# A chunked attention + feed-forward kernel: memory kept in PSUM, layer norm split and moved, second half of the feed-forward matmuls and of the compose stage moved

**Profiler page.** How to read it: one execution, slowest core, us unless ns; L and a number is a source line. 1 busy time by engine, 2 the same in 40 slices (tenths; PEclk the granted TensorE clock), 3 DMA queues, 4 the chain that set the end, 5 groups by cost and what they waited for, 6 DMA issues and landing times.

```text
span 1662.1 us, 14574 instructions; the slowest of 8 cores (1657.0 to 1662.1 us)
## 1 busy us (share of the span) xinstructions
PE 757.1 (46%) x5125; PEld 420.4 (25%) x5125; DVE 632.4 (38%) x1119; ACT 386.7 (23%) x924; POOL 238.0 (14%) x129
## 2 busy tenths in 40 slices
PE   0000335455444546454555446464555454464644
PEld 0000213232322324232323223231323132232312
DVE  0000244344453443343444534444434535344441
ACT  0111212222232312222222223122222223222222
POOL 1101000101111111102011111102011111111023
PEclk9999957766676868677666768676767767686767
DMA  9455100010101000010101010000101010100001
GB/s 177 103 124 126 26 1 27 1 53 0 53 1 53 0 27 26 0 53 1 52 0 53 1 53 1 26 27 1 52 1 53 0 52 1 52 1 1 27 1 51
DMA packets 18121, 56.49 MB, mean 34 GB/s; under 512 B 1217, under 2 KB 5249, under 8 KB 18050
## 3 DMA queue, kind: packets, MB, share of 16 engines
q0 software_dynamic: 8000, 20.97, 6.1%
q1 hardware_dynamic: 10050, 34.59, 5.8%
HBM read 41.98 MB, written 16.78 MB: 35 GB/s over the span
## 4 chain that ended last, share of the span: by engine, by line
PE 39%; DVE 25%; ACT 11%; DMA 9%; DVEq 6%; issue 6%; ACTq 3%; POOL 1%; POOLq 0%
PE pb L124 12%; PE pb L485 7%; PE pb L369 5%; DVE pT_sb L634 5%; ACT e_bf L318 5%; DVE negm L606 4%; PE pb L378 3%; PE pb L388 3%; DMA stage<-th 3%; ACTq L322 3%; DVEq L648 2%; DVE attT_bf L671 2%; DMA stage<-thn 2%; DMA stage<-phn 2%; ACT xnT_sb L297 2%
## 5 line engine op out<-in xcount | busy, mean ns | idle before, releaser
L246 POOL TENSOR_TENSOR stage<-fscr 128x1024 f32<-128x1024 bf16 x32 | 77.5, 2422 | 1224.8 <-ACT fscr L139 770.5
L358 PE MATMUL pb<-ident_sb,xn_bf 128*128 128x128 bf16 x256 | 29.8, 309 | 317.7 <-DVE xn_bf L550 173.3
L318 ACT ACTIVATE e_bf<-pb,negms 128x256 bf16<-128x256 f32 x256 | 117.2, 483 | 196.8 <-DVE negms L611 196.8
L124 PE MATMUL pb<-cos_r,xnT_sb 128*128 128x512 bf16 x512 | 149.9, 458 | 25.6 <-DVE out_sb L686 25.6
L139 ACT ACTIVATE fscr<-pb 128x512 bf16<-128x512 f32 x128 | 74.7, 597 | 370.1 <-PE pb L124 361.4
L634 DVE CAST pT_sb<-pb 128x512 bf16<-128x512 f32 x128 | 79.5, 684 | 205.7 <-PE pb L425 205.7
L124 PE MATMUL pb<-sin_r,xnT_sb 128*128 128x512 bf16 x512 | 134.2, 423 | 48.7 <-ACT fscr L139 48.7
L485 PE MATMUL pb<-wo_r,attT_bf 128*128 128x512 bf16 x256 | 113.7, 624 | 71.8 <-DVE attT_bf L671 71.8
L476 PE MATMUL pb<-ident_sb,amn_bf 128*128 128x128 bf16 x128 | 18.7, 300 | 204.3 <-DVE amn_bf L662 204.3
L358 PEld LDWEIGHTS pb<-ident_sb,xn_bf 128*128 128x128 bf16 x256 | 26.0, 143 | 318.6 <-issue 318.6
L369 PE MATMUL pb<-xnT_sb,wq_b 128*128 128x256 bf16 x512 | 84.8, 345 | 38.1 <-ACT xnT_sb L297 38.1
(11 more groups left out here) (89 smaller groups left out, 1133.4 us busy)
## 6 DMA issues: line engine op xcount, KB each, us to landing
x_sb<-x SPq DMA_DIRECT2D x16, 1024.0 KB, 4.9
y<-out_sb SPq DMA_DIRECT2D x16, 1024.0 KB, 4.1
stage<-th POOLq DMA_DIRECT2D x4, 1024.0 KB, 5.9
stage<-thn POOLq DMA_DIRECT2D x4, 1024.0 KB, 9.1
stage<-ph POOLq DMA_DIRECT2D x4, 1024.0 KB, 5.4
stage<-phn POOLq DMA_DIRECT2D x4, 1024.0 KB, 8.4
wq_b<-wq POOLq DMA_DIRECT2D x1, 1024.0 KB, 16.1
wk_b<-wk POOLq DMA_DIRECT2D x1, 1024.0 KB, 21.8
```

Of the source, the lines that this page charges most:

```text
L124: li = t_.matmul(pb[6 + half][:, :], xnT_sb[:, ppf + 256 * dt + 128 * u: ppf + 256 * dt + 128 * u + 128], w_s[:, 1024 * dt + 512 * half: 1 ...
L246: g.tensor_mul(stage[:, 0:1024], fscr[:, 0:1024], fscr[:, 0:1024])
L318: sc.activation(e1_bf[:, 2048 * u + 256 * c2: 2048 * u + 256 * c2 + 256], sl, AF.Exp, bias=negms[:, c:c + 1], scale=0.125, accum_out=den[: ...
L358: li = t_.matmul(pb[xmap[dt // 2]][:, 128 * (2 * (dt % 2) + u): 128 * (2 * (dt % 2) + u) + 128], xn_bf[:, 1024 * u + 128 * dt: 1024 * u + ...
```

**Starting point.**

| | before |
|---|---|
| time, median of 3 runs | 1664.73 us (1663.79 to 1687.62) |
| the profiled execution's own time, and its span | 1663.81 us, 1662.1 us |
| busy: PE, PE weight load, DVE, ACT, POOL | 757.1, 420.4, 632.4, 386.7, 238.0 us |
| first transposes of `xn` begin | 181.4 us |
| one chunk, transposes of `xn` (L358) to the next chunk's, 900.58 to 992.74 | 92.2 us |
| PE busy and granted clock in Q, K, V and K's transpose, 904.8 to 917.0 | 12.20 us, 0.87 |
| PE busy and granted clock at the end of the chunk, 981.4 to 992.4 | 1.75 us, 0.50 |
| DVE busy at the end of the chunk, same stretch | 9.03 us |
| memory matmuls at the end of the chunk (L505, L513), first start to last end | 981.28 to 983.14 us |
| normalisation L550 x2; magnitude adds L159 x2 in the same stretch | 1.54; 2.35 us |
| chain of waits, shares of the span | PE 39%, DVE 25%, ACT 11%, DMA 9%, DVEq 6%, issue 6%, ACTq 3% |

**Computes.**

```python
# attention, scanned over 16 chunks of L = 256 rows, 8 heads of 64
q, k, v = xn @ Wq, xn @ Wk, xn @ Wv
def step(carry, inp):
    mem, z = carry
    sq = elu(q_s) + 1.0
    att_mem = sq @ mem / (sq @ z)
    sk = elu(k_s) + 1.0
    mem = mem + sk.T @ v_s            # per head, 64 x 64
    z = z + sk.sum(over the chunk)
    att_dot = softmax(q_s @ k_s.T / 8)
    att = gate * att_mem + (1.0 - gate) * (att_dot @ v_s)
    return (mem, z), att
attn = outs @ Wo
# feed-forward
real = xn @ cos(theta + theta_noise)
imag = xn @ sin(phi + phi_noise)
y = x + attn + sqrt(real**2 + imag**2)
```

**Modification.** Bank use: `pb[0]` and `pb[1]` hold the memory sums through all 16 chunks (accumulated in PSUM); Q, K, V, transposes and compose use only `pb[2]` to `pb[5]`, and `pb[6]`, `pb[7]` hold only feed-forward results. The SBUF sum (`mem32`, `z32`) is gone, and `memz_bf` is copied from PSUM in mid-chunk. The layer norm of chunk t+1 is split in two: statistics during softmax(0) of chunk t, `ln_chain` on ACT after softmax(0), normalisation after the probability copies of u = 1. The copies to `xnT_sb` and `kT_bf` go from ACT to DVE. PE's order becomes scores(0), ffn(0), probsT(0), scores(1), ffn(1), probsT(1), compose(0), compose(1), memory matmuls. The scaling of the probabilities is eight `tensor_scalar_mul` of 256 columns in place of one `tensor_tensor` of 2048.

```diff
-        def ffn_mms(t_, tf, u, r1wait):
+        def ffn_mms(t_, tf, u):
             ppf = 2048 * (tf % 2)
-            t_.wait_ge(s_r1, r1wait)
...
             def ln_chain(tt):
                 sc.wait_ge(s_ln, tt + 1)
...
+                if tt >= 1:
+                    sc.wait_ge(s_xa, 2 * tt)
...
-                sc.wait_ge(s_xnt, t + 1)
-                if t >= 2:
-                    sc.wait_ge(s_ff, 8 * (t - 2) + 8)
-                for j in range(4):
-                    li = sc.activation(xnT_sb[:, pp + 512 * j:pp + 512 * j + 512],
-                                       pb[[0, 1, 2, 5][j]][:, :], AF.Copy)
-                li.then_inc(s_xne, 1)
-                sc.wait_ge(s_kt, t + 1)
-                sc.activation(kT_bf[:, 0:512], pb[2][:, :], AF.Copy)
-                sc.activation(kT_bf[:, 512:1024], pb[5][:, :],
-                              AF.Copy).then_inc(s_kte, 1)
...
-                    if u == 1 and t + 1 < nch:
+                    if u == 0 and t + 1 < nch:
                         ln_chain(t + 1)
...
                 t_.wait_ge(s_xa, 2 * t + 2)
                 if t >= 1:
-                    t_.wait_ge(s_me, t)
-                    t_.wait_ge(s_r1, 2 * t)
+                    t_.wait_ge(s_amn, 2 * t)
                     t_.wait_ge(s_bl, 2 * t)
                 for dt in range(NKT):
+                    if dt == 4 and t >= 1:
+                        t_.wait_ge(s_r1, 2 * t)
                     for u in range(2):
-                        li = t_.matmul(pb[xmap[dt // 2]][:, 128 * (2 * (dt % 2) + u):
+                        li = t_.matmul(pb[2 + dt // 2][:, 128 * (2 * (dt % 2) + u):
...
+                for u in range(2):
+                    t_.wait_ge(s_ve, 2 * t + 2)
                     t_.wait_ge(s_sk, t + 1)
                     if u == 1:
                         t_.wait_ge(s_pte, 2 * t + 1)
...
+                    if t >= 1:
+                        ffn_mms(t_, t - 1, u)
                     t_.wait_ge(s_pr, 2 * t + u + 1)
...
-                    bank_ad = pb[0] if u == 0 else pb[2]
-                    bkA = pb[6] if u == 0 else pb[3]
-                    bkB = pb[7] if u == 0 else pb[4]
-                    bank_mt = pb[1] if u == 0 else pb[5]
-                    bh0 = pb[6] if u == 0 else pb[2]
-                    bh1 = pb[7] if u == 0 else pb[3]
-                    t_.wait_ge(s_pte, 2 * t + u + 1)
-                    t_.wait_ge(s_ve, 2 * t + u + 1)
+                for u in range(2):
+                    bank_ad = pb[2] if u == 0 else pb[4]
+                    t_.wait_ge(s_pte, 2 * t + 2)
+                    if u == 1:
+                        t_.wait_ge(s_bl, 2 * t + 1)
+                        t_.wait_ge(s_amn, 2 * t + 1)
+                        t_.wait_ge(s_r1, 2 * t + 1)
...
+                    bkA = pb[3] if u == 0 else pb[5]
+                    bkB = pb[4] if u == 0 else pb[2]
+                    bank_mt = pb[5] if u == 0 else pb[3]
+                    bh0 = pb[2] if u == 0 else pb[4]
+                    bh1 = pb[3] if u == 0 else pb[5]
...
-                pescores(0)
-                if t >= 1:
-                    ffn_mms(t_, t - 1, 0, 2 * t - 1)
-                peprobsT(0)
-                pescores(1)
-                pecompose(0)
-                if t >= 1:
-                    ffn_mms(t_, t - 1, 1, 2 * t + 1)
-                peprobsT(1)
-                pecompose(1)
-                t_.wait_ge(s_bl, 2 * t + 1)
+                if t >= 1:
+                    t_.wait_ge(s_me, t)
                 for kt in range(2):
                     for h in range(8):
                         t_.matmul(pb[0][0:64, 64 * h:64 * h + 64],
...
-                                  start=(kt == 0 and h == 0),
-                                  stop=(kt == 1 and h == 7),
+                                  start=(t == 0 and kt == 0 and h == 0),
+                                  stop=(t == nch - 1 and kt == 1 and h == 7),
...
+            bn_xn_stats(0)
+            bn_xn_affine(0)
             for t in range(nch):
...
-                if t >= 1:
-                    v.wait_ge(s_md, t)
-                    v.tensor_add(mem32[:, :], mem32[:, :], pb[0][0:64, :])
-                    v.tensor_add(z32[:, :], z32[:, :], pb[1][0:64, 0:8])
-                    v.drain()
...
+                v.wait_ge(s_xnt, t + 1)
+                if t >= 2:
+                    v.wait_ge(s_ff, 8 * (t - 2) + 8)
+                for j in range(4):
+                    li = v.tensor_copy(xnT_sb[:, pp + 512 * j:pp + 512 * j + 512],
+                                       pb[2 + j][:, :])
+                li.then_inc(s_xne, 1)
...
+                v.wait_ge(s_kt, t + 1)
+                v.tensor_copy(kT_bf[:, 0:512], pb[4][:, :])
+                v.tensor_copy(kT_bf[:, 512:1024],
+                              pb[5][:, :]).then_inc(s_kte, 1)
...
                 li.then_inc(s_sk, 1)
+                if t >= 1:
+                    v.wait_ge(s_md, t)
+                    mz3 = memz_bf[0:64, :].rearrange("p (h c) -> p h c", c=65)
+                    v.tensor_copy(mz3[:, :, 0:64],
+                                  pb[0][0:64, :].rearrange("p (h c) -> p h c",
+                                                           c=64))
+                    v.tensor_scalar_add(mz3[:, :, 64:65],
+                                        pb[1][0:64, 0:8].unsqueeze(2),
+                                        1.0 / 64.0).then_inc(s_me, 1)
+                for u in range(2):
...
+                    if u == 0 and t + 1 < nch:
+                        bn_xn_stats(t + 1)
                     v.wait_ge(s_e1, 2 * t + u + 1)
...
-                    v.tensor_tensor(
-                        pr_bf[:, 2048 * u:2048 * u + 2048].rearrange(
-                            "p (c q) -> p c q", q=256),
...
+                    for h in range(8):
...
+                        li = v.tensor_scalar_mul(
+                            pr_bf[:, 2048 * u + 256 * h:2048 * u + 256 * h + 256],
+                            e1_bf[:, 2048 * u + 256 * h:2048 * u + 256 * h + 256],
+                            rdb[:, c:c + 1])
...
                     li.then_inc(s_pte, 1)
+                    if u == 1 and t + 1 < nch:
+                        bn_xn_affine(t + 1)
...
-                mx_pr(0)
-                pte(0)
-                mx_pr(1)
-                compose_dve(0)
-                pte(1)
-                compose_dve(1)
-                if t + 1 < nch:
-                    bn_xn(t + 1)
-                if t >= 1:
+                if u == 1 and t >= 1:
                     ffn_dve(v, t - 1, 0)
                     ffn_dve(v, t - 1, 1)
```

**Forecast.** No engine is full; one serial chain of 92.2 us through each chunk bounds the time. Savings of 9.3 and 3.7 us make 13 a chunk, about 193 over 15 chunks: 1472 us; predicted 1474, range 1450 to 1510.

**Outcome.** Change in run time: -8.9%.

| | before | after |
|---|---|---|
| time, median | 1664.33 us (10 runs) | 1516.88 us (9 runs) |
| ratio after to before | | 0.9113, 95% interval 0.9103 to 0.9123 |
| span of the profiled execution | 1662.1 us | 1514.8 us |
| mean of 15 chunks, first copy to `xnT_sb` to the next chunk's | 90.7 us | 81.4 us |
| granted clock, mean of the slowest core | 0.747 | 0.806 |

The change made the kernel 147 us faster; 193 us were forecast, and 1516.9 us lies above the range of 1450 to 1510.

A forecast was written before the change was run, and what follows sets the result against it.

The forecast's parts named there:

- 10.0 us for compose(0): Second half of a chunk: compose(0) would take about 10.0 us, with the next chunk's normalisation partly in its way.
- The second half: End of scores(1) to end of last projection: 41.0 us falls to 37.3 as softmax(1) and ffn(1) overlap, saving 3.7.
- Compose(1): End of the second half: compose(1) would take 10.8 us, as it waits for the residual adds of u = 0.
- The chunk's end: Last output projection to first Q matmul: 15.9 us falls to about 6.6, magnitude adds running beside the transposes, saving 9.3.
- the sum: Whole kernel: 13 us saved a chunk, over 15 chunks about 193 us, giving 1472 us.
- its slower case: PE's clock staying at 0.50 in Q, K, V and ffn, plus late magnitudes: 1740 us; chance of slower 0.01.

**Why the prediction was wrong in size and right in direction.**

**What made the kernel faster.** Two waits left the chain of each chunk: the layer norm of the next chunk, which had stood at the chunk's end with PE idle, and part of ffn(1) (the second half of the feed-forward matmuls), which had stood alone behind compose(0). Each can be priced between kernels that are free of the collision told in the next point. With the changed kernel's normalisation moved before the probability copies the time is 1448.41 us, and with only POOL's second-half work delayed 1453.15. With the layer norm put back to the chunk's end it is 1551.80, so that move is worth 103.4 us against the first of these; with ffn(1) put back behind compose(0) it is 1520.70, so the overlap is worth 67.6 us against the second, which has the normalisation in the same place, and 72.3 against the first. PE's clock, faster in the better kernels, is included in both. The two sum to 171 to 176 of the 217 us between 1664.97 and 1448.41; the remaining 41 to 46 us have no run of their own, and their cause is argued from lengths alone. These account for about as much: the memory adds left the chunk's end and the magnitude adds now run beside the transposes, and even with the layer norm back at the end, that end takes 12.7 us on average against 15.5 before, 2.9 us less a chunk or 43 us in 15 chunks.

**The main cause of the missing 45 us: in compose(0) DVE waited for POOL.** The step that failed is the prediction's 10.0 us for compose(0) "with the normalisation partly in its way": it measured 14.6. A compose stage had taken 9.6 us, so the step leaves 0.4 us for a normalisation that had cost 1.54 us a pair at the old chunk's end, where POOL is idle, and it has no term for POOL. In the new place POOL starts its squares at the same moment (963.49 and 963.63 us in the chunk shown). The pair took 4.60 us and the m2t multiply behind it 2.51 for 0.69. With POOL's start alone moved behind them, and DVE's program unchanged, both fell to 1.53 and 0.69 us and the kernel took 1453.15 us, 64 us less than the changed kernel's 1516.88; with the normalisation moved instead, 1448.41 us, 68 us less. That is 4.2 to 4.6 us a chunk, for a term that was 4.6 too small.

The trace of the kernel before had shown such a wait in every chunk with feed-forward work, the other way round: DVE's scaling of the probabilities, which has two SBUF inputs, began first, and POOL's squares took 2.95 us beside it, where they take 1.89 alone.

```profile
930.19 2.29 DVE L618 TENSOR_TENSOR pr_bf<-e_bf,rdb 128x2048 bf16<-128x2048 bf16 x1
...
931.28 2.95 POOL L246 TENSOR_TENSOR stage<-fscr 128x1024 f32<-128x1024 bf16 x1 [45.21 <-ACT fscr L139]
```

**The second half, forecast 3.7 us shorter, came out 1.6 longer.** The mechanism was right: ffn(1) beside softmax(1) took 13.0 us, the copies of the probabilities 3.5, both as forecast. With the layer norm put back to the chunk's end, and thus no collision, the whole half took 37.5 us for 37.3 forecast. The collision took the gain and more. Compose(1) was under-priced by 0.7 us (11.5 for 10.8); 0.4 of that is its first matmuls, which are held until the residual adds of u = 0 are done and took 1.06 us at a granted clock of 0.50, for the 0.64 us of compose(1) before, at 0.98.

**The chunk's end, forecast 9.3 us shorter, was 9.7 shorter** (15.9 to 6.2). As forecast, the magnitude adds ran beside the transposes, and the copies took 2.47 us on DVE, 2.5 in the forecast (ACT had taken 2.07).

**PE's clock, which the sum left as it was, rose.** The prediction kept the old lengths of the first-half stretches, and its slower case feared a lower clock. The granted clock went from 0.747 to 0.806 over the span (1 is 2.4 GHz, 0.5 is 1.2 GHz). In the chunk of the kernel before that the prediction was read from, scores(0) and the second part of ffn(0) ran like this (stretch and its length, busy us of PE, PEld, DVE, ACT and POOL, then the granted clock):

```profile
922.00:923.10 1.10, 1.05 (x9) 0.62 (x10) 0.00 (x0) 0.00 (x0) 0.00 (x0) 0.50 0.00 0
...
930.80:936.10 5.30, 5.30 (x20) 2.11 (x20) 1.68 (x1) 0.94 (x2) 2.95 (x1) 0.68 0.01 3
```

and in the changed kernel, the stretch up to and with scores(0), and the second part of ffn(0) with probsT(0) behind it:

```profile
1008.70:1013.60 4.90, 0.66 (x10) 0.47 (x10) 3.54 (x7) 1.06 (x1) 0.00 (x0) 1.00 0.00 0
...
1021.00:1025.00 4.00, 3.73 (x22) 1.87 (x23) 2.96 (x7) 1.23 (x4) 1.93 (x1) 1.00 0.00 0
```

The same 16 matmuls of ffn(0) took 5.30 and 3.61 us, and the 8 of scores(0) 1.05 and 0.62. That gave 2.1 us in that chunk, 1.7 in ffn(0) and 0.4 in scores(0). It isn't gained in each: the kernel before has chunks with the short ffn(0) too, so that over the chunks with feed-forward work the stretch from scores(0) to probsT(0) fell by 1.1 us on average (12.2 to 11.1), and behind the first its chunks run from 89.2 to 94.2 us.

**The base was one of its longer chunks, and the errors partly cancel.** The trace's 15 chunks before average 90.7 us where the prediction took 92.2, and the first chunk, without feed-forward work, gained 7.3 us (80.0 to 72.7) where it was counted like the rest. The clock worked the other way. Without the collision the kernel took 1448 to 1453 us, 19 to 24 less than the 1472 of the sum; so the collision cost more (64 to 68 us) than the 45 that were missing, and that the sum missed by only 45 is in part luck.

**What to carry to other kernels.**

A DVE operation's duration read from one place need not hold in another, where POOL is busy. Before DVE work that touches only SBUF is moved, look at what POOL does at the new moment: here each of the three DVE operations that met POOL took 1.5 to 1.8 us more. In a trace such a wait looks like slow work: the same line with the same shapes has two durations, and its ends follow POOL's ends. Look for a gap on DVE in which POOL idles too (here the 5 us before the probability copies); where DVE can't move, one wait that starts off-path POOL work later does nearly as well (1453.15 against 1448.41 us).

**What the runs showed of the hardware that was not expected.**

- DVE and POOL waited for each other by whole operations. The normalisation (f32 in, bf16 out, both in SBUF) went from 1.53 to 4.60 us a pair, and a multiply of two SBUF operands from 0.69 to 2.51, each ending 0.55 us behind a POOL operation; POOL's own went from 1.89 to 2.16 and from 2.34 to 2.60. The DVE copies of the probabilities, which read PSUM, kept their duration beside POOL's squares: 2.48 us for four at 943.98, with POOL at work from 943.89 to 945.78.
- The eight scalings of the probabilities took 1.66 us for u = 1, with POOL idle, and 3.30 us for u = 0, where POOL squares beside them; one `tensor_tensor` of 2048 had taken 2.29. For u = 0 it ended (942.07) before ffn(0) did (942.98) and cost nothing.
- The order of PE's work changed the clock that it was granted: 0.72 before (300 to 1500 us), 0.78 after (300 to 1400), 0.79 with the normalisation early and 0.71 with ffn(1) put back (both 300 to 1300). The amount of idle time does not explain it: from 300 to 1300 us PE was busy for 595 us with ffn(1) put back, at 0.71, and for 561 us in the changed kernel, at 0.79, and the two kernels take nearly the same time. What in the order decides it, no run shows. But it moves the price of a reordering: ffn(1) put back costs 4.5 us a chunk against the kernel with POOL delayed. Its own stretch, the second half, gives 3.3 of them and the magnitudes that come late at the chunk's end 0.6; 0.8 more stand between the first Q matmul and the end of scores(0), where the Q matmuls run slower (98.2 us over the kernel for 88.0).
